# Attention with relative positions and an FP4 feed-forward gate: another order of the small jobs, grouped value products, and relative copies on two engines

### Which function is being tuned?

```python
def fp4_quant_dequant(x):                # blocks of 16 along the last axis
    ...
    scale = jnp.maximum(jnp.max(jnp.abs(xb), axis=-1, keepdims=True) / 6.0, 1e-12)
    q = _GRID[jnp.searchsorted(_MID, jnp.abs(xb / scale))] * jnp.sign(xb / scale) * scale
...
x = L0_attn_x                            # (4, 512, 128)
xn = layernorm(x)
rk, rv = embK[idx], embV[idx]            # idx[q, k] = clip(k - q, -64, 64) + 64
q, k, v = proj(Wq, bq), proj(Wk, bk), proj(Wv, bv)        # 16 heads of 8
w = softmax(einsum('bhqd,bhkd->bhqk', q, k) + einsum('bhqd,qkd->bhqk', q, rk))
out = einsum('bhqk,bhkd->bhqd', w, v) + einsum('bhqk,qkd->bhqd', w, rv)
s = out.transpose(0, 2, 1, 3).reshape(4, 512, 128) @ Wo.T + bo
h = silu(fp4_linear(xn, w_gate)) * fp4_linear(xn, w_up)   # 352 wide
return x + s * silu(fp4_linear(h, w_down))
```

### Which lines change?

All slots of small jobs are set anew, with the steps of the quantisations that feed them. The values' products of a group of four heads, two half groups in two slots before, are made in one slot; the relative values' products, two steps in each of two slots before, are made four in the slot behind. The copies of the relative products of even groups go from ScalarE to VectorE, where they stand behind the slot's score row; those of odd groups stay. The quantisation of the input of the feed-forward part starts earlier.

```diff
--- before.py
+++ after.py
@@ -75,15 +75,15 @@
 
 LAG_EXP, LAG_T, LAG_EV, LAG_PV = 2, 4, 5, 10
 
-UNIT_JOBS = {"xq": 4, "gate": 8, "up": 12, "ht": 21, "down": 25, "pvt": 33, "at": 45, "wo": 48}
-
-BATCH_JOBS = {"xn": 3, "q": 6, "v": 18, "k": 22}
-
-RELV_SLOTS = (22, 22, 23, 23, 26, 26, 27, 27, 30, 30, 31, 31, 34, 34, 35, 35)
+UNIT_JOBS = {"xq": 4, "gate": 5, "up": 9, "ht": 16, "down": 17, "pvt": 29, "at": 44, "wo": 46}
+
+BATCH_JOBS = {"xn": 3, "q": 7, "v": 22, "k": 27}
+
+RELV_SLOTS = (23,) * 4 + (27,) * 4 + (31,) * 4 + (35,) * 4
 RELV_STEPS = len(RELV_SLOTS)
 RELV_END = 36
 W_SLOT = 0
-TAIL = 53
+TAIL = 51
 SLOTS = HEADS - NH + TAIL
 
 
@@ -93,15 +93,13 @@
     return u if o == 0 and 0 <= u < UNITS else None
 
 
-X_FIRST = {5: 0, 6: 1, 7: 2, 8: 2, 11: 3}
+X_FIRST = {-9: 0, -8: 1, -7: 2, 0: 2, 1: 3, 2: 3}
 
 
 def due_x(n, place):
 
-    if n == X_FIRST[place]:
-        return 0
-    u = due(n, place)
-    return u + 1 if u is not None and u + 1 < UNITS else None
+    u = 0 if n == X_FIRST[place] else due(n, place)
+    return u if u is not None and (u or n == X_FIRST[place]) else None
 
 
 def due_batch(n, offset):
@@ -468,8 +466,8 @@
                     load_window(g - 2)
                 if due_batch(n, 15):
                     write_q_parts(due_batch(n, 15))
-                if due_batch(n, 32):
-                    write_k_parts(due_batch(n, 32))
+                if due_batch(n, 36):
+                    write_k_parts(due_batch(n, 36))
                 for i in range(6):
 
                     if due_batch(n, 33 + i):
@@ -480,12 +478,12 @@
                         load_q(2 * due_batch(n, QT * NH + 1 + i) + 1, i)
                     if n == 1 + i:
                         load_q(1, i)
-                v = due(n, 44)
+                v = due(n, 42)
                 if v is not None:
                     if v:
                         sp.wait_ge(g_end, 2 * v)
                     sp.dma_start(x_end[:, :], x_u[v]).then_inc(s_xe, 16)
-                v = due(n, 52)
+                v = due(n, 50)
                 if v is not None:
                     sp.wait_ge(g_end, 2 * (v + 1))
                     sp.dma_start(out_u[v], y_end[:, :]).then_inc(s_out, 16)
@@ -596,16 +594,16 @@
                     d_rows_of(n // GRP + AHEAD - 1)
                 if n % GRP == 0 and n // GRP + 1 < GROUPS:
                     zero_edge(n // GRP + 1)
-                u = due_x(n, 6)
+                u = due_x(n, -8)
                 if u is not None:
                     quant_t(0, u, xn[:, u, :])
-                u = due_x(n, 11)
+                u = due_x(n, 2)
                 if u is not None:
                     finish_quant(0, u)
+                u = due(n, 12)
+                if u is not None:
+                    quant_t(1, u, f_g[:, :])
                 u = due(n, 15)
-                if u is not None:
-                    quant_t(1, u, f_g[:, :])
-                u = due(n, 18)
                 if u is not None:
                     finish_quant(1, u)
                 v = due(n, 38)
@@ -628,7 +626,7 @@
                         pool.wait_ge(m_full, JOB[("at", v - 1)] + 1)
                     pool.tensor_tensor(att[:, :].rearrange("p (h d) -> p h d", d=DK), pv_q[:, :, :],
                                        rinv[:, :].unsqueeze(2).to_broadcast([P, NH, DK]), ALU.mult).then_inc(g_att, 1)
-                v = due(n, 50)
+                v = due(n, 48)
                 if v is not None:
 
                     y = y_end[:, :]
@@ -794,7 +792,7 @@
                 if v is not None:
                     act.wait_ge(t_pv, 2 * GRP * (v + 1))
                     act.activation(pv_sb[:, :], p_pv[:, :], ACT.Copy).then_inc(a_pv, 1)
-                if n % GRP == 2 and n // GRP + AHEAD < GROUPS:
+                if n % GRP == 2 and n // GRP + AHEAD < GROUPS and (n // GRP + AHEAD) % 2:
                     copy_rel(n // GRP + AHEAD)
                 if n == 15:
                     act.wait_ge(g_etab, 2)
@@ -995,17 +993,25 @@
             dve.wait_ge(g_own, 2)
             dve.tensor_reduce(own_row[:, :], own_src[:, :, :], AX.X, ALU.max).then_inc(v_const, 1)
 
+            def copy_even_rel(g):
+
+                dve.wait_ge(t_r, 2 * (g + 1))
+                dve.wait_ge(s_dw[(g - DRING) % BRING], 16 * ((g - DRING) // BRING + 1))
+                dve.tensor_copy(d_rows[:, g % DRING, :, :].rearrange("p a b -> p (a b)"), p_r[:, :]).then_inc(a_r, 1)
+
             for n in range(SLOTS):
                 if n < HEADS:
                     partial_rows(n)
-
-                u = due(n, 16)
+                if n % GRP == 2 and n // GRP + AHEAD < GROUPS and (n // GRP + AHEAD) % 2 == 0:
+                    copy_even_rel(n // GRP + AHEAD)
+
+                u = due(n, 13)
                 if u is not None:
                     quant_exponent(1, u)
-                u = due(n, 17)
+                u = due(n, 14)
                 if u is not None:
                     quant_m(1, u)
-                u = due(n, 18)
+                u = due(n, 15)
                 if u is not None:
                     quant_round(1, u)
                 v = due(n, UNIT_JOBS["wo"] + 1)
@@ -1031,22 +1037,22 @@
                     if v:
                         dve.wait_ge(g_att, 5 * v)
                     dve.transpose(relT[:, :, :, :].rearrange("p h i d -> p (h i d)"), p_rv[:, :]).then_inc(v_rel, 1)
-                u = due_x(n, 5)
+                u = due_x(n, -9)
                 if u is not None:
                     quant_max(0, u, xn[:, u, :])
-                u = due_x(n, 6)
+                u = due_x(n, -8)
                 if u is not None:
                     quant_scale(0, u)
                     quant_recip(0, u)
-                u = due_x(n, 7)
+                u = due_x(n, -7)
                 if u is not None:
                     quant_exponent(0, u)
-                u = due_x(n, 8)
+                u = due_x(n, 0)
                 if u is not None:
                     if u == 0:
                         dve.wait_ge(v_round, 1)
                     quant_m(0, u)
-                u = due_x(n, 11)
+                u = due_x(n, 1)
                 if u is not None:
                     quant_round(0, u)
                 u = due(n, UNIT_JOBS["gate"] + 1)
@@ -1067,11 +1073,11 @@
                 if u is not None:
                     job_full(dve, "up", u)
                     dve.tensor_tensor(f_g[:, :], f_g[:, :], p_m[:, 0:F], ALU.mult).then_inc(m_free, 1)
-                u = due(n, 14)
+                u = due(n, 11)
                 if u is not None:
                     dve.wait_ge(m_free, JOB[("up", u)] + 1)
                     quant_max(1, u, f_g[:, :])
-                u = due(n, 15)
+                u = due(n, 12)
                 if u is not None:
                     quant_scale(1, u)
                     quant_recip(1, u)
@@ -1243,8 +1249,9 @@
                 if LAG_T <= n < HEADS + LAG_T:
                     turn_probs(n - LAG_T)
                 g, half = divmod(n - LAG_PV, GRP)
-                if 0 <= g < GROUPS and half < 2:
-                    pv(g, half)
+                if 0 <= g < GROUPS and half == 0:
+                    pv(g, 0)
+                    pv(g, 1)
                 for step in range(RELV_STEPS):
                     v = due(n, RELV_SLOTS[step])
                     if v is not None:
```

### What does the profiler show before the change?

The page is one execution under the profiler, slowest core; times in us unless marked ns, Lnnn a source line. Parts: engine busy times, 40 slices in busy tenths (PEclk is TensorE's granted clock), DMA queues, the critical chain, the costliest instruction groups (busy, mean ns, idle before and its releaser), DMA issues.

```text
span 523.1 us, 16697 instructions
## 1 busy us (share of the span) xinstructions
PE 401.8 (77%) x6431; PEld 318.1 (61%) x6431; DVE 339.5 (65%) x936; ACT 373.3 (71%) x733; POOL 318.0 (61%) x400
## 2 busy tenths in 40 slices
PE   3315777969787878797987878888787888888982
PEld 1103555857666666676766666677666766776771
DVE  6797587874866467766566467765868665756541
ACT  2214897976787877878586877868787868886850
POOL 5474455673766757685556658765767566675344
PEclk9999999998999999999798999989999989998996
DMA  6586564367434343457434253376634434343200
GB/s 181 137 149 146 136 185 137 99 190 190 118 108 122 113 134 106 150 154 180 124 108 114 86 148 107 94 218 165 149 109 128 127 112 129 121 118 102 63 13 15
DMA packets 93194, 66.51 MB, mean 127 GB/s; under 512 B 4988, under 2 KB 92862, under 8 KB 93118
## 3 DMA queue, kind: packets, MB, share of 16 engines
q1 hardware_dynamic: 93118, 65.47, 45.8%
HBM read 42.25 MB, written 23.21 MB: 125 GB/s over the span
## 4 chain that ended last, share of the span: by engine, by line
PE 49%; DVE 14%; DMA 11%; issue 11%; POOL 6%; ACT 6%; SPq 2%; DVEq 0%; POOLq 0%; ACTq 0%
PE p_t L1100 12%; PE p_pv L1202 11%; PE p_s L1174 8%; DMA d_skew<-d_rows 6%; PE p_rv L1225 4%; PE p_m L1100 4%; DVE t_b L958 3%; PE p_m L1263 3%; PE p_m L1276 3%; DMA win<-d_skew 2%; DVE t_b L964 2%; PE p_r L1161 2%; ACT lrow L708 2%; DVE lrow L934 2%; ACT pT L716 2%
## 5 line engine op out<-in xcount | busy, mean ns | idle before, releaser
L934 DVE CUSTOM_DVE_ANT_1 lrow<-p_s,win 128x512 f32<-128x512 f32 x240 | 164.8, 687 | 151.2 <-PE p_s L1174 144.4
L708 ACT ACTIVATE lrow<-lrow,mins 128x512 f32<-128x512 f32 x256 | 187.1, 731 | 1.2 <-DVE mins L934 1.2
L716 ACT ACTIVATE pT<-p_t 128x512 f32<-128x512 f32 x256 | 154.1, 603 | 30.3 <-PE p_t L1100 30.3
L1100 PE MATMUL p_t<-ident,lrow 128*128 128x128 f32 x1024 | 159.8, 279 | 13.5 <-ACT pT L716 13.3
L1100 PEld LDWEIGHTS p_t<-ident,lrow 128*128 128x128 f32 x1024 | 121.7, 144 | 26.0 <-ACT lrow L708 13.0
L1174 PE MATMUL p_s<-k_st,q_st 96*128 96x128 bf16 (+1 forms) x640 | 102.2, 259 | 5.6 <-DMA k_st<-d_parts 4.5
L576 POOL TENSOR_TENSOR d_rows<-d_rows,steps 128x512 f32<-128x512 f32 x64 | 85.8, 1340 | 5.0
L1202 PE MATMUL p_pv<-pT,vv 128*9 128x128 f32 x2048 | 82.9, 281 | 0.0
L573 POOL TENSOR_TENSOR steps<-band,d_rows 128x512 f32<-128x512 f32 x64 | 68.0, 1062 | 9.5 <-ACT d_rows L724 9.4
L1174 PEld LDWEIGHTS p_s<-k_st,q_st 96*128 96x128 bf16 x640 | 49.1, 100 | 17.2 <-DMA k_st<-d_parts 4.8
L1202 PEld LDWEIGHTS p_pv<-pT,vv 128*9 128x9 f32 x2048 | 44.0, 91 | 23.2 <-issue 22.5
(11 more groups left out here) (145 smaller groups left out, 620.5 us busy)
## 6 DMA issues: line engine op xcount, KB each, us to landing
d_skew<-d_rows SPq DMA_DIRECT2D x64, 256.0 KB, 3.2
win<-d_skew SPq DMA_DIRECT2D x32, 512.0 KB, 3.9
win<-d_skew SPq DMA_DIRECT2D x32, 384.0 KB, 3.5
d_parts<-qk_parts SPq DMA_DIRECT2D x12, 224.0 KB, 3.5
k_st<-d_parts SPq DMA_DIRECT2D x8, 336.0 KB
k_st<-d_parts SPq DMA_DIRECT2D x8, 224.0 KB
d_parts<-qk_parts SPq DMA_DIRECT2D x12, 128.0 KB, 2.9
q_st<-d_parts SPq DMA_DIRECT2D x16, 96.0 KB
```

Source lines behind the costliest of these rows:

```text
L708: act.activation(lrow[:, n % LRING, :], lrow[:, n % LRING, :], ACT.Exp, bias=mins[:, n % 8:n % 8 + 1], scale=-1.0).then_inc(a_p, 1)
L716: act.activation(pT[:, n % PRING, :, :].rearrange("p a b -> p (a b)"), p_t[n % 2][:, :], ACT.Copy)\
L934: dve.tensor_tensor_reduce(halves[0], halves[1], rel, -1.0, BIG, ALU.add, ALU.min, mins[:, n % 8:n % 8 + 1]).then_inc(v_l, 1)
L1100: return pe.transpose(dst, src, ident[0:rows, 0:rows])
```

### How long did it take before?

| quantity | before |
|---|---|
| median of 3 runs | 520.75 us (520.37 to 522.61) |
| the profiled execution: time, span | 525.43 us, 523.1 us |
| TensorE, granted clock | 401.8 us busy (77%), 0.966 |
| VectorE | 339.5 us (65%) |
| ScalarE | 373.3 us (71%) |
| GpSimd | 318.0 us (61%) |
| queue of hardware transfers | 65.47 MB, 45.8% of 16 engines |

### Faster or slower?

Slower: a run takes 1.6% more time than it did.

The changed kernel took 530.66 us (median of 4 runs, 526.76 to 531.80) beside 521.40 us for the kernel before on the same chip: a ratio of 1.0164, with a 95% interval of 1.0105 to 1.0222. It is slower by 1.6%, where 502 us was forecast. The profiled execution took 531.18 us, with a span of 529.0 us and a mean granted clock of 0.942 (0.966 before).

What follows compares the result with a forecast made beforehand. TensorE was taken to bound the kernel; 14.9 + 12.9 + 4 - 11 + 11 + 5 made 37 us, of which half, 18 us, was counted. This gave 502 us, between 485 and 521.

Steps and rivals of the forecast that it cites:

- the sum: Whole kernel: gains and losses 14.9 + 12.9 + 4 - 11 + 11 + 5 = 37 us, of which half, 18 us, was counted.
- the output projection would wait 27 us: TensorE at wo, one slot after the value transposes: 1.7 us a unit, 27 us for 16 units, 4 us less than before.
- ht 11 us behind GpSimd: ht, one slot after its last rounding with two GpSimd steps between: estimated 0.7 us a unit, 11 us more.
- The three old waits: TensorE behind VectorE: value transposes behind output bias 30.8 us, down behind gate 14.9, attention transpose behind up 12.9; last two forecast gone.
- The halving of the sum: Whole kernel: a freed TensorE runs into ScalarE and the window transfers, so 18 of 37 us was counted.
- The 862 ns: VectorE's quantisation step, which with the new copy of about 605 ns precedes the value transposes' reader in its slot.
- Joining the half groups: Values' products on TensorE: saves about half of the 23.2 us that their weight loads idle, 11 us.
- Relief of ScalarE, 5 us: Half the relative copies leave ScalarE, 19 us of its time; as it caused few waits, 5 us gained.
- The feared way to end slower: VectorE's copy waits for the transfer emptying its d_rows buffer, holding score rows: 0.8 us for each of 30 copies; slower 0.16.
- the 535 us: Kernel time if VectorE's 30 copies each wait 0.8 us for their buffer's transfer and the gains are cut to 10 us.
- the forecast of 18 us less: Whole kernel: half of the summed 37 us gain, giving 502 us; chance of faster 0.76.

### Why was the prediction wrong?

The main cause: the new order puts the next batch's key and query steps into the slots in which the hidden rows of the feed-forward part are quantised, ahead of what TensorE waits for. With these steps moved four slots away, and with them the transfers that follow, the ratio to the kernel before fell from 1.0164 to 0.9973, and the net loss was gone. With the old order of the jobs, but the grouping and VectorE's copies kept, it was 0.990. With the copies alone put back on ScalarE it stayed at 1.014, with the grouping alone undone at 1.0187. The runs do not separate the casts and splits from the writes and the key product that move with them; with the key loads alone moved the ratio was 1.0189.

- **The step that failed: the sum gave nothing to the next batch's steps.** It priced a unit in which VectorE has the new copy and one quantisation step ahead of the value transposes' reader, and counted it 16 times. But the diff also moves the key job from slot 22 to 27 and the query job from 6 to 7, while the quantisation step goes from slot 17 to 14, and the prediction never placed what hangs on these jobs. In units 1, 5 and 9 VectorE now also casts the next keys there (1.69 us, 0.59 where nothing disturbed it), and GpSimd's split of the keys, 1.88 us, runs beside the quantisation step, which takes 1.21 us instead of 0.51. In units 0, 4 and 8 the split of the queries makes it 1.49 us. From the score row of slot 13 to that of slot 15 it is 7.2 us in unit 5, against 5.1 in a unit without batch work and 5.1 in unit 5 once the key job is moved. Moving both sets of steps away gave back 1.9%, about 10 us.
- **The lengthening by itself is not new.** Above 0.51 and 0.59 us the lengthened steps and casts make 3 x (1.10 + 0.70) + 3 x 0.98 = 8.3 us in the changed kernel. By the same count the kernel before has as much: 6.6 us in the quantisation step, which was lengthened in 14 units, and 1.7 us in the casts. What is new is that the batch's steps stand in slots 13 and 14 with the quantisation step, where the casts stood in slots 8 and 12 before.
- **Waits counted as time.** The forecast was that the output projection would wait 27 us behind the value transposes' reader, and ht 11 us behind GpSimd. Measured between 70 and 500 us: 25.6 and 16.2 us. The three old waits, 58.6 us, had gone from the list. As a count of these waits the sum was close, and still the 16.8 us taken off them did not become time: with the batch's steps moved away, where the waits were 25.1 and 14.6 us, the kernel was only as fast as before. The halving of the sum for what a freed TensorE runs into had no row behind it.
- **The first unit is a second loss, and its cause is open.** By the ends of ScalarE's copies the changed kernel lost, against the old order with the same grouping and copies, 323.3 - 314.4 = 8.9 us in units 1 to 11 and 31.8 - 25.1 = 6.7 us in unit 0. Moving the batch's steps gave back 8.7 us of the first and 0.6 us of the second. From 65 to 85 us, in unit 0 and the start of unit 1, TensorE's mean granted clock was 0.74 in the changed kernel and 0.74 with the steps moved, 0.91 in the old order with grouping and copies, and 1.00 in the kernel before; whether that is a cause or follows from an idle TensorE was not separated.
- **The 862 ns that the prediction names for the quantisation step was a mean of two cases**, not the step's own length: before, 14 of 16 executions took about 0.98 us, with GpSimd at work beside them, and two 0.51 to 0.53 us. In the new order ten of sixteen took 0.51 us and six 1.21 to 1.50 us. The Trainium skill, page "SBUF — State Buffer", section "SBUF: two separate sides", says that VectorE and GpSimd share one pair of ports as an exclusive lock, held for a whole instruction, which an operation of VectorE with two inputs in SBUF contends for against an operation of GpSimd that reads SBUF. The traces agree: each of the lengthened steps ended about 0.38 us after the GpSimd instruction that was running when it began.
- **Joining the half groups would save 11 us of idle weight loads.** The idle time of the values' products fell from 23.2 to 12.7 us, as forecast, but came back elsewhere. TensorE's weight loads waiting for "issue" between 70 and 500 us, first in the kernel before and then in the changed one (total us, times, longest us):

```profile
PEld p_pv L1202 <- issue: 21.3, 120, 0.3
...
PEld p_s L1174 <- issue: 3.9, 16, 0.3
PEld p_rv L1225 <- issue: 1.5, 1, 1.5
```
```profile
PEld p_s L1180 <- issue: 13.4, 63, 0.4
...
PEld p_rv L1231 <- issue: 10.5, 58, 0.3
PEld p_pv L1208 <- issue: 9.9, 58, 0.3
```

  The gap stands where TensorE goes from one kind of work to the next. The sum over the three is 26.7 us before and 33.8 after, so of this idle time nothing was saved. In time, undoing the grouping alone changed nothing that can be told apart (1.0187 for 1.0164).
- **Relief of ScalarE, 5 us.** Its busy time fell from 373.3 to 360.7 us, but TensorE's wait for its copies only from 9.6 to 7.8 us. Grouping and copies together, 16 us in the sum, gained about 1% in the old order, some 5 us (between 0.1 and 1.9%).
- **The feared way to end slower, VectorE's copy waiting for its buffer's transfer,** did not happen: no such wait is listed for the 30 copies, and without them the time was the same. The kernel did end slower, by another way; that the 535 us worked out for this fear lie near the 530.66 measured is luck.
- **What the order was worth without the next batch's work:** the last four units took 101.1 us for 106.6 before. The old order with grouping and copies had 103.4 us, so of these 5.5 us the order itself has about 2.3. At 5.5 us for four units, sixteen would gain 22 us, and the forecast of 18 us less would fit a kernel that only had such units. The twelve units that prepare a batch did not gain that once the steps were moved: they took 345.9 us, 345.4 before. So this reach to sixteen units is not shown.

### What carries over to other kernels?

Where steps of two periods (each unit, each batch) share engines, lay out the slots of both before pricing a move, and price the busiest unit as well as the plain one. A step's mean duration on VectorE can be a mix of cases with and without GpSimd beside it: look at its shortest and longest execution. And a count of waits on the bounding engine does not add up to time: with the same grouping and copies, the old order kept 55.4 us of the three old waits and was faster than the new order with 41.8 (ratios of 0.990 and 1.0164).

### What did the runs show of the hardware?

The same instruction on VectorE (128 x 352 float32, two inputs) took 0.51 us with GpSimd idle, and in the changed kernel 1.21 to 1.50 us when it started in the middle of a GpSimd instruction; the cast of 128 x 896 took 0.59 and 1.69 us. Each time VectorE ended about as long after that GpSimd instruction: 0.38 us in the step (14 lengthened ones before, six after), 0.48 us in the casts. Which engine came first decided who waited. Where the cast started 0.01 us ahead of GpSimd, it took 0.61 us and GpSimd's instruction 1.75 us, where 61 of the 64 like it took 1.26 to 1.45 us:

```profile
228.31 0.61 DVE L876 CAST qk_parts<-qk 128x896 bf16<-128x896 f32 x1
228.32 1.75 POOL L574 TENSOR_TENSOR d_rows<-d_rows,steps 128x512 f32<-128x512 f32 x1
```

TensorE's granted clock fell after a stop of the score rows. In the changed kernel TensorE was busy for 2.27 of the 5 us from 362 us on; the granted clock then went from full (2.4 GHz) to 0.72 in the mean and to half (1.2 GHz). Stretches of the changed kernel: us, then each engine's busy time, PEclk as the third column from the end.

```profile
362.00:367.00 5.00, 2.27 (x22) 1.77 (x19) 0.17 (x1) 3.00 (x7) 0.00 (x0) 1.00 0.93 222
367.00:370.00 3.00, 2.41 (x40) 1.67 (x40) 2.62 (x7) 2.30 (x4) 1.89 (x3) 0.72 0.30 65
370.00:375.00 5.00, 3.04 (x50) 2.40 (x42) 3.50 (x11) 1.32 (x2) 1.64 (x2) 0.50 0.98 210
```

The kernel before had full clock from 350 to 375 us. In the changed kernel the products of the probabilities' transposes took 421 ns in the mean from 371 to 375 us, 275 ns from 355 to 360. So part of a stop is paid again in slower products behind it; how much of the 1.6% that is was not measured by itself. An estimate of the time at half clock, 2 x (1 - mean granted clock) x span, is 61 us for the changed kernel (0.942, 529.0 us), 36 for the kernel before (0.966, 523.1), 47 with the batch's steps moved (0.955, 520.5) and 24 for the old order with grouping and copies (0.977, 514.8). TensorE's busy time for the same 6431 products rose from 401.8 to 415.4 us. The clock alone does not set the time: with the steps moved the kernel had more time at half clock than the kernel before, and was not slower.
